# 249 unread bf16 products of 512 columns in TensorE's string of a two-layer decoder

## The diff under test

TensorE's string gets two more letters, `h` (95 times) and `m` (154 times), in 90 groups of 1 to 8; the digits and their order stay. Each letter is one product of 128 rows and 128 x 512 bf16, whose two operands are both read from the table `shapes` (its f32 words taken as bf16), written to `bank_heads` (`h`) or `bank_mamba` (`m`) and read by nobody. Ahead of it TensorE waits until the tile that last used that bank has had it read. Two steps of the kernel note which tile that is.

```diff
@@ TURNS["pe"], first and two last full lines @@
-        "00000000011000000000201121000011001011001001111100100110102012000102100220010022110201210220012022100022"
...
+        "0000hh0hh000hh01hhh1000hhh00000hhh020112100hhh0hhh0110hhhh0101hhhhhhhh10hh010hhhhhhhh0111110hhhhh0100110"
...
+        "mm5576m765655677655675755765755576675566766566m66mmm66666666mmm66666666mmm66666667mmm767mmm7mmm7mmm7mmm7"
+        "mmm7mmmmm76mm677mm777777mmmmm7767777677776677777777mmm77777777766766mm66767mm76766mmm7767766777677766777"
...
-def turns(engine, steps):
+def turns(engine, steps, fillers):
 
     done = {}
-    for tile in map(int, TURNS[engine]):
+    for turn in TURNS[engine]:
+        if turn in fillers:
+            yield fillers[turn], None, None
+            continue
+        tile = int(turn)
         n = done.get(tile, 0)
...
             mm, tr = pe.matmul, pe.transpose
+            dense = wt["shapes"][:, 0:W // 2].bitcast(BF16)
+            shared = {}
+
+            def filler(k, last_read):
+                def step(i, g):
+                    if k in shared:
+                        pe.wait_ge(*at(*shared[k], last_read))
+                    mm(bank[0][k][:], dense[:, 0:P], dense, start=True, stop=True)
+                return step
...
                     pe.wait_ge(*at(*ahead(i, g), "m_skip11"))
+                shared[3] = i, g
                 wide(g, 3, wt["inT"][:, 384:512], flat(T[g]), "m_xs1")
...
                             pe.wait_ge(*at(*ahead(i, g), "x_sum3"))
+                        shared[2] = i, g
...
-            ])
+            ], {"m": filler(3, "m_skip11"), "h": filler(2, "x_sum3")})
```

More of the change, by code:

```diff
@@ new lines @@
+        "10201200010210hh02200100221hhhhh1h020hhhh121022001202210hh0h022hhh0hh0hhhhh1hhhh12112121201020110120m201"
+        "0mmm01210112mm20010000120000mmmmm0000201000100000000100002100001212201212021220120102mm202mm220020210mmm"
+        "m1002012101mmm1002210100120002002112011111111221111231111331111313111331111111133121333333321331113mm3m1"
+        "23123mm211232mmm213123131122132232232mmm3222112222132222311133123221312222232222m334222444342234443432hh"
+        "hhhh332433424hh442244343442m233242434343232434243232424m4224m2mm2224324324342434m34343434354554533453335"
@@ new lines @@
+        "55344334543533333333345433333333453333443334355543hh35545hhhhhhhh3534533m54545mmmmm5mm533533mm3353545343"
+        "5434333mm3335435355435mm545455mm45656566564466544445665444546644444444566444454444666446446444464mm45656"
+        "mm6mmm546546446565m44mmm446564446544564mm444mm446464456645656mm65666576577676757775665766777557777555577"
+        "5676755mmmmm7mm757676756755555556mmmmmmm755767m67555555mmm55555675557mm77657mm767577757mm75755776m77655m"
+        "mm5576m765655677655675755765755576675566766566m66mmm66666666mmm66666666mmm66666667mmm767mmm7mmm7mmm7mmm7"
@@ L129 @@
+        "mmm7mmmmm76mm677mm777777mmmmm7767777677776677777777mmm77777777766766mm66767mm76766mmm7767766777677766777"
+        "677767767"
     ),
@@ L195, in sig, with run @@
             return sequence[q][g]
-        def run(eng, engine, steps):
-            assert tiles * len(steps) == len(TURNS[engine])
-            for step, i, g in turns(engine, steps):
+        def run(eng, engine, steps, fillers={}):
+            assert tiles * len(steps) == sum(turn not in fillers for turn in TURNS[engine])
+            for step, i, g in turns(engine, steps, fillers):
                 step(i, g)
```

## The program it belongs to

```python
x = _layernorm(x + _L0_attn_ref(x, ...))            # state-space scan (4 heads of 64), gated
x = _layernorm(x + _L0_xattn_ref(x, ctx, mask, ...))  # one head over the context, masked softmax
x = _layernorm(x + _L0_ffn_ref(x, ...))             # 8 experts, each picks its top 32 tokens
x = _layernorm(x + _L1_attn_ref(x, ...))            # linear attention, elu + 1
x = _layernorm(x + _L1_xattn_ref(x, ctx, ...))      # 16 heads of 8 over the context, softmax
x = _layernorm(x + _L1_ffn_ref(x, ...))             # 6 experts, top 2, all computed, weighted sum
```

## Where the time went without the edit

| what | value |
|---|---|
| median of 3 runs | 959.75 us |
| the profiled execution | 962.4 us, span 960.6 us |
| TensorE busy, products (PE) | 839.0 us, 87% of the span (idle 121.6 us) |
| VectorE, ScalarE, GpSimd busy | 615.7, 527.6, 219.0 us |
| chain that ended last, by engine | PE 59%, DVE 16%, ACT 11%, issue 10% |
| mean granted clock of TensorE | 0.932 |
| product of L802 (PT, A), mean of the run | 312 ns |
| product of L802 between 588 and 624 us | 285 ns |

### One profiled run, no edit

One profiled execution on the slowest core, in us unless ns is written; L12 is line 12 of the kernel. 1 busy time (PEld: TensorE's weight loads), 2 busy tenths in 40 slices (PEclk: granted clock), 3 DMA queues, 4 the chain that ended last, 5 costly groups with the idle time before them and its releaser, 6 DMA issues.

```text
span 960.6 us, 20309 instructions
## 1 busy us (share of the span) xinstructions
PE 839.0 (87%) x7912; PEld 572.4 (60%) x7912; DVE 615.7 (64%) x2022; ACT 527.6 (55%) x942; POOL 219.0 (23%) x305
## 2 busy tenths in 40 slices
PE   4879879898998999898998898988898889976896
PEld 2337647676654566665765567655765576733565
DVE  5865586664868754677857677486785647644334
ACT  4543634556575498766484554846364447633542
POOL 2433243113122003321133104320052141100000
PEclk9989999999999799999999899999998799955799
DMA  9200122032032001032003300040203020220000
GB/s 320 79 1 12 34 61 51 4 89 67 25 82 73 2 1 36 1 77 67 3 2 97 79 1 3 2 111 18 61 3 78 1 57 13 68 67 13 1 1 23
DMA packets 23275, 42.85 MB, mean 45 GB/s; under 512 B 2814, under 2 KB 16652, under 8 KB 21388
## 3 DMA queue, kind: packets, MB, share of 16 engines
q1 hardware_dynamic: 23180, 41.55, 15.7%
HBM read 26.60 MB, written 14.68 MB: 43 GB/s over the span
## 4 chain that ended last, share of the span: by engine, by line
PE 59%; DVE 16%; ACT 11%; issue 10%; POOL 3%; SPq 1%; DMA 0%; POOLq 0%; DVEq 0%; ACTq 0%
PE bank L856 9%; PE bank L869 8%; PE bank L649 6%; PE bank L668 5%; PE bank L457 3%; PE bank_heads L802 3%; PE bank L452 3%; PE bank L592 3%; PE bank L788 3%; PE bank L637 2%; DVE sm L903 2%; DVE st L910 2%; PE bank L680 2%; PE bank L524 1%; POOL sm L1578 1%
## 5 line engine op out<-in xcount | busy, mean ns | idle before, releaser
L1578 POOL TENSOR_TENSOR sm<-sm,neg_half 128x4 f32<-128x4 f32 x56 | 60.4, 1078 | 558.0 <-DVE sm L924 539.7
L856 PE MATMUL bank<-T,w_we 128*128 128x512 f32 x192 | 106.0, 640 | 8.3 <-ACT HF L1536 8.1
L1536 ACT ACTIVATE HF<-bank,w_columns 128x512 f32<-128x512 f32 x96 | 65.6, 686 | 82.1 <-PE bank L856 81.6
L869 PEld LDWEIGHTS bank<-w_we,HF 128*128 128x128 f32 x768 | 94.0, 196 | 16.7 <-issue 15.9
L869 PE MATMUL bank<-w_we,HF 128*128 128x128 f32 x768 | 96.1, 280 | 0.2 <-DVE R L1347 0.2
L1515 ACT ACTIVATE PT<-bank 128x512 f32<-128x512 f32 x128 | 74.1, 596 | 33.7 <-PE bank L788 31.3
L903 DVE TENSOR_REDUCE sm<-bank 128x4 f32<-128x512 f32 (+1 forms) x104 | 65.1, 644 | 42.5 <-PE bank_heads L763 19.6
L1347 DVE SCALAR_TENSOR_TENSOR R<-bank,sm,R 128x128 f32<-128x128 f32 x192 | 53.9, 343 | 42.7 <-PE bank L869 42.7
L649 PE MATMUL bank<-A,w_w 128*128 128x128 f32 x512 | 72.3, 284 | 7.6 <-ACT HT L1471 3.9
L1597 POOL TENSOR_SCALAR PT<-w_shapes,sm 128x128 f32<-128x128 f32 x128 | 53.0, 433 | 99.5 <-DVE sm L1042 73.0
L649 PEld LDWEIGHTS bank<-A,w_w 128*128 128x128 f32 x512 | 62.4, 191 | 20.2 <-ACT HT L1471 9.6
(11 more groups left out here) (220 smaller groups left out, 1765.8 us busy)
## 6 DMA issues: line engine op xcount, KB each, us to landing
KS<-k_parts SPq DMA_DIRECT2D x16, 384.0 KB, 6.0
QS<-q_parts SPq DMA_DIRECT2D x16, 384.0 KB, 5.6
w_w<-in_w_w SPq DMA_DIRECT2D x2, 2048.0 KB, 13.0
k_parts<-PT SPq DMA_DIRECT2D x16, 256.0 KB, 3.0
q_parts<-HT SPq DMA_DIRECT2D x8, 384.0 KB, 2.6
A<-in_x SPq DMA_DIRECT2D x8, 256.0 KB, 3.0
CT<-in_ctxT SPq DMA_DIRECT2D x8, 256.0 KB
A<-in_ctx SPq DMA_DIRECT2D x8, 256.0 KB, 3.1
```

The costliest lines, as they stand in the source:

```text
L856: mm(bank[g][0][:], wt["we1"][:, e, f * P:(f + 1) * P], flat(T[g]), start=True, stop=True).then_inc(counted["e_up"][g], 1)
L869: last = mm(bank[g][1][:, b * P:(b + 1) * P], HF[e % 2][g][:, f, b * P:(b + 1) * P], wt["we2"][:, e, f, :], start=(f == 0), stop=(f == FT1 ...
L1536: act.activation(HFW[g][:, 2 * (e % 2) + f, :], bank[g][0][:], ACT.Gelu, bias=col["b1"][:, n:n + 1]).then_inc(counted["e_act"][g], 1)
L1578: pool.tensor_tensor(sm[6][g][:, first:first + GB], sm[7][g][:, 0:GB], neg_half[:], ALU.pow)\
```

## Measured

The edit saved 2.9% of the run time.

The changed kernel takes 935.76 us (median of 4 runs, 931.79 to 938.78), against 959.88 us before (median of 4 runs, 958.43 to 967.48); the ratio on record is 0.9706, with a 95% interval of 0.9663 to 0.975 (the two medians divided give 0.975). The profiled execution took 938.78 us, with a span of 937.0 us. Its four runs order themselves by the clock: 938.78 and 938.67 us at a mean granted clock of 0.985, 932.85 us at 0.993, 931.79 us at 0.996.

The account below looks back on a forecast made before the run. TensorE's string of steps was taken to set the order, busy 839.0 of 960.6 us. Of 24 us gained at a higher clock, 80% is 19 us; less 2 us overrun, net 17 us: 942.5 us, range 926 to 958 us.

Parts of the forecast that it names:

- The direction and the cause: In TensorE's waits: 249 unread products hold the clock up, so real products take less time; faster by over 0.2%, chance 0.81.
- The price: Overrun where waits were only tenths of a microsecond or have moved: an estimated 2 us against the gain.
- the forecast's slow case: Waits shift; 83 products delay real work 0.2 us each, 17 us; clock returns 10 us; 967 us; slower chance 0.14.
- the stretch at 840 to 912 us: Clock 0.62 there: 55.8 us of TensorE's busy time become about 37.8; two thirds of 18 us saved count, 12 us.
- the stretches ahead of it: At 732 to 780, 312 to 360, 24 to 216 us: 6.5, 4 and 7.5 us, two thirds of which is 12 us.
- a deduction of a fifth: Over all stretches: 80% of 24 us taken, 19 us, since some early waits are too long for eight products.
- the factor 285/421: In low-clock stretches: busy time shrinks by this, from 421 ns to 285 ns for one product of the heads' values.
- two thirds of what is saved: In all four low-clock stretches: the share of saved TensorE time counted as on the path, 12 us and 12 us.
- the 24 us counted ahead of all deductions: Over all four low-clock stretches: 12 us from 840 to 912 us plus 12 us from the other three.

## Looking back

### Why the prediction was right, and which steps missed

**The direction and the cause were right.** It said that TensorE's real products lose time at 1.2 GHz and that unread products in the waits would hold the clock at 2.4 GHz. The kernel went from 959.88 to 935.76 us (ratio 0.9706, 0.9663 to 0.975), inside the range of 926 to 958 us, while the granted clock of the profiled execution rose from 0.932 to 0.985. The main cause is the clock: TensorE's own products ran at 2.4 GHz for more of the time. With all 249 products cut from 512 to 32 columns, the same instructions and waits left the clock at 0.936 and the time unchanged (ratio 0.998, 0.9939 to 1.0021). The work behind 844.64 us of the trace before took 111.19 us there; it took 112.18 us with only the 197 earlier products kept, 105.32 us with all 249 and 99.31 us with only the last 52. The clock in its first 50 to 63 us was 0.56, 0.54, 0.82 and 0.97. And in the stretches where the clock was 1.00 both before and after, the same work took 608.07 us before and 608.39 us after: nothing is gained there.

**The price was overstated.** The prediction set 2 us against the gain for products that delay real work. Where the clock was full in both kernels the changed one lost 0.32 us in 608 us, with some 110 of the products in that time; two long pieces of it are 123.18 us before and after, with 14 products, and 140.33 us before (582.72 to 723.05), 140.35 us after (572.62 to 712.97), with 19. The cause of the low price is the place: with each group put one step later, the same 14 products cost 2.13 us and the whole kernel took 980.14 us, slower than before by 1.64% (0.91 to 2.38%) although its clock was 0.962 to 0.978, against 0.926 to 0.943 before. That is also how the forecast's slow case, in which products delay real work, could have come about.

**The size by stretch was wrong in both directions, and that the sum came out near is luck.** The prediction counted 12 us from the stretch at 840 to 912 us, taking the clock there as full after the change. It gave 5.9 us, since the clock fell again: between 858 and 879 us of the trace after it was 0.51. With only the last 52 of the 249 products kept, the clock of that part was 0.97 and it gave 11.9 us. Even that does not confirm the 12 us, for the sum behind it treated all 55.8 us of busy time as stretched by the clock, where the clock of 0.62 puts about three quarters of the stretch at 1.2 GHz; counted so, it would have been 9 us.

For the stretches ahead of it the prediction counted 12 us before a deduction of a fifth; they gave 17.7 us in this pair of traces. By stretch: 4.4 us up to 216 us, where 5.0 were counted; 4.4 us at 312 to 360 us, where 2.7 were counted; 7.7 us at 732 to 784 us, where 4.3 were counted; and 1.3 us net between 500 and 723 us, which was not counted. Two terms were short. Busy time was taken to shrink by the factor 285/421 = 0.68, the ratio of one product of 128 columns at the two levels; products of 512 columns, of which those stretches have more, took 1061 ns at the lower level against 592 ns at full clock, a factor of 0.56. And two thirds of what is saved was taken as on the path. The work between 313.68 and 338.27 us of the trace before took 24.59 us at a clock of 0.79, and 20.51 us at 1.00 after, 4.1 us less. By that clock 10.3 us of it ran at the lower level, and 0.68 would give back 3.3 us of these, even with all of it on the path. With 0.56 for every product it would be 4.5 us, so about nine tenths came through there.

The deduction of a fifth was made for early waits that eight products don't fill; the clock of the first 480 us was 1.00 all the same. The two parts that were off, 5.9 and 17.7 us, add up to 23.6 us, near the 24 us counted ahead of all deductions, because one error covers the other.

**Part of the 17.7 us is that execution's luck.** The prediction took the low stretches of one trace as fixed. Some aren't: between 723 and 785 us the kernel before took 61.70 us at a clock of 0.81, and the kernel that keeps only the last 52 products, none of them there, took 54.02 us at 1.00 for the same work. The 7.7 us that this pair of traces shows there can't be put down to the products with certainty. That the kernel gains is shown by all runs: the fastest of 17 runs of the kernel before, 955.92 us, is above the slowest of the changed one, 938.78 us.

### What to carry to other kernels

Read the granted clock by stretch before counting a busy TensorE as full: products here took 1.5 to 1.8 times as long at the lower level, and unread products of 512 columns in the waits gave back 24 us of 960 here. Put them ahead of the step that waits, no more than the wait holds (0.215 us for each product of 512 columns at full clock); here, one step later they turned a gain of 3% into a loss of 1.6%. The instructions alone don't do it: with 32 columns the same 249 products gave nothing.

### What was not expected

The clock fell although TensorE had no long wait. In the trace after, between 846 and 858 us, TensorE was busy 8.20 of 12 us, with one wait of 1.64 us and one of 1.65 us; from 858 us on it ran at the lower level, and stayed there while busy 20.30 of 21 us.

```profile
846.00:858.00 12.00, 8.20 (x84) 4.22 (x81) 6.28 (x19) 4.59 (x9) 2.24 (x2) 1.00 0.07 25
858.00:879.00 21.00, 20.30 (x165) 9.87 (x165) 4.36 (x17) 10.71 (x21) 0.00 (x0) 0.51 0.01 2
```

The Trainium skill, TensorE: Matmul & The Clock Gate, section "Why this matters for your kernels", advises to avoid long idle gaps between bursts of products, so that the clock does not drop. Avoiding them was not enough here: it dropped with no gap in those 12 us longer than the two told above. What sets the moment of the fall and of the return is left open.

Where the clock falls differs between executions of the same work. Thirteen runs of the kernel before span 955.92 to 969.88 us at clocks of 0.943 to 0.926, on the whole the faster at the higher clock. The four runs of the changed kernel span 7 us in the same way.
